# Routed experts computed on gathered tiles of 128 tokens instead of densely for every token

**Trace summary.** One profiled execution on the slowest core, in us unless ns is written; L12 is line 12 of the kernel. 1 busy time (PEld: TensorE's weight loads), 2 busy tenths in 40 slices (PEclk: granted clock), 3 DMA queues, 4 the chain that ended last, 5 costly groups with the idle time before them and its releaser, 6 DMA issues. The chain is left out here.

```text
span 1468.0 us, 19261 instructions
## 1 busy us (share of the span) xinstructions
PE 1252.4 (85%) x6866; PEld 1021.5 (70%) x6866; DVE 795.7 (54%) x1645; ACT 566.9 (39%) x1343; POOL 380.0 (26%) x365
## 2 busy tenths in 40 slices
PE   5889889788875899999999999999548999988535
PEld 5778788687864788888888888888435554544223
DVE  5567676685645344444443435333433666774577
ACT  4455464564533232323232332322025444443143
POOL 2133232331310122222212222212230424251124
PEclk9799999999996899999999999999659999988655
DMA  6000000000014302031130203030100000000002
GB/s 225 1 1 2 1 0 0 0 0 0 1 34 135 87 1 87 14 73 47 40 86 0 86 0 87 1 87 1 53 1 0 1 0 1 0 1 1 0 26 93
DMA packets 26295, 46.71 MB, mean 32 GB/s; under 512 B 1230, under 2 KB 11198, under 8 KB 26238
## 3 DMA queue, kind: packets, MB, share of 16 engines
q1 hardware_dynamic: 26238, 45.97, 10.7%
HBM read 41.64 MB, written 4.33 MB: 31 GB/s over the span
## 5 line engine op out<-in xcount | busy, mean ns | idle before, releaser
L1032 DVE TENSOR_TENSOR hid<-py,gated 128x512 f32<-128x512 f32 x120 | 82.9, 691 | 291.5 <-POOL gated L978 259.3
L954 ACT ACTIVATE gated<-pg 128x512 f32<-128x512 f32 x120 | 71.8, 598 | 362.5 <-PE pg L915 362.5
L978 POOL TENSOR_TENSOR gated<-gated,weight_all 128x512 f32<-128x512 f32 x96 | 124.2, 1294 | 298.7 <-ACT gated L954 297.3
L926 PEld LDWEIGHTS acc<-w2T,hidT 128*128 128x128 f32 x1440 | 188.1, 192 | 17.0 <-DVE hidT L1041 7.4
L926 PE MATMUL acc<-w2T,hidT 128*128 128x256 f32 x1440 | 193.8, 285 | 2.3 <-DVE hidT L1041 1.9
L915 PE MATMUL py<-xnT,w1T 128*128 128x512 f32 x720 | 191.3, 401 | 0.0
L915 PE MATMUL pg<-xnT,w1T 128*128 128x512 f32 x720 | 187.3, 396 | 0.0
L915 PEld LDWEIGHTS pg<-xnT,w1T 128*128 128x128 f32 x720 | 136.2, 189 | 32.1
L333 POOL TENSOR_TENSOR prob<-prob,row_inv 128x462 f32<-128x462 f32 (+1 forms) x96 | 82.3, 873 | 242.5 <-DVE row_inv L495 242.5
L915 PEld LDWEIGHTS py<-xnT,w1T 128*128 128x128 f32 x720 | 128.5, 191 | 21.7
L616 PE MATMUL score<-m,xnT 128*128 128x462 f32 (+1 forms) x576 | 136.0, 376 | 4.9 <-DVE u L508 3.9
(11 more groups left out here) (237 smaller groups left out, 1857.8 us busy)
## 6 DMA issues: line engine op xcount, KB each, us to landing
weight_all<-weight_rows SPq DMA_DIRECT2D x16, 1024.0 KB, 9.5
weight_all<-weight_rows SPq DMA_DIRECT2D x16, 512.0 KB, 9.8
x_res<-in_x SPq DMA_DIRECT2D x1, 4096.0 KB, 17.1
out<-x_res SPq DMA_DIRECT2D x8, 512.0 KB, 2.6
w1s<-in_L_ffn_W SPq DMA_DIRECT2D x4, 512.0 KB, 7.8
w2s<-in_L_ffn_W SPq DMA_DIRECT2D x2, 768.0 KB, 11.5
wqs<-in_L_xattn_Wq SPq DMA_DIRECT2D x1, 1024.0 KB, 10.6
wos<-in_L_xattn_Wo SPq DMA_DIRECT2D x1, 1024.0 KB, 13.1
```

The lines of the kernel that those rows point to most:

```text
L926: last = pe.matmul(acc[j // 2][:, (j % 2) * D:(j % 2 + 1) * D], hidT[c % 3][i][:, j * P:(j + 1) * P], g["w2T"][k][:, c, :], start=(c == 0 ...
L954: act.activation(gated[bank][:, :], pg[bank][:, :], ACT.Silu).then_inc(s["silu_done"], 1)
L978: gp.tensor_tensor(gated[bank][:, :], gated[bank][:, :], weight_all[:, c - SHARED, :], ALU.mult).then_inc(s["silu_weighted"], 1)
L1032: dve.tensor_tensor(hid[c % 3][:, :], py[bank][:, :], gated[bank][:, :], ALU.mult).then_inc(s["hid_done"], 1)
```

**Old kernel.**

- median of 3 runs: 1485.11 us
- profiled execution, its own time: 1469.86 us
- span of the profile: 1468.0 us
- busy: TensorE matmul (PE): 1252.4 us, 85%
- busy: VectorE (DVE): 795.7 us, 54%
- busy: ScalarE (ACT): 566.9 us, 39%
- busy: GpSimd (POOL): 380.0 us, 26%
- mean DMA rate: 32 GB/s

**Reference program.**

```python
scores = softmax(xf @ gate_w.T)                  # xf: layer-normed x, (T, 256)
top_vals, top_idx = top_k(scores, 2)
w_dense = zeros((T, E)).at[arange(T)[:, None], top_idx].set(top_vals)
h = einsum('td,ehd->teh', xf, W1)                # W1: (8, 384, 256)
y, g = split(h, 2, axis=-1)
eo = einsum('teh,edh->ted', y * silu(g), W2)     # W2: (8, 256, 192)
z = einsum('te,ted->td', w_dense, eo) + gated_mlp(xf, Ws1, Ws2)
```

**Modification.** The shared MLP stays as it was, 3 chunks per block. For the routed experts, each block's two choices per token become two row numbers in a table in DRAM (each expert has a region of 4096 rows; positions are counted by matmuls with a triangular matrix and a running base). GpSimd scatters the normalized rows of the block into the table, 8 indirect DMAs of 128 rows per block. When all blocks are done, the table is worked off in 71 tiles of 128 rows of one expert each (the most that 8192 rows and 8 experts can need). SyncE loads a tile, TensorE turns it, multiplies it by the expert's weights (chosen by a number read into a register), and the result is stored over the tile's rows in the table. The second attention gathers two rows per token, 8 indirect DMAs per block, and VectorE adds them to x with their weights. The table is zeroed by one DMA issued in the first weight stage. The weights come transposed in DRAM, so the expert layer's turning of weights on TensorE falls away; the routed weights are split during the blocks, by ScalarE and GpSimd. Loops in the expert layer are unrolled.

```diff
+                sp.dma_start(xd.rearrange("(p r) d -> p (r d)", p=P).rearrange("p (a z) -> p a z", z=ZERO),
+                             g["zeros"][:, :].unsqueeze(1).to_broadcast([P, ROWS * D // P // ZERO, ZERO])).then_inc(g["xd_zeroed"], 16)
...
+                sp.wait_ge(g["xd_zeroed"], 16)
...
-ROUTED = E * H2 // P
+UP = 2 * H2
 SHARED = NS * H2 // P
-HCH = SHARED + ROUTED
...
+REGION = T
+TILES_B = T * TOP_K // P + E - 1
+DUMMY_ROWS = (E - 1) * P
+ROWS = E * REGION + DUMMY_ROWS
...
-        def pe_block(pe, n, par, nxt):
-            for c in range(HCH):
-                if c + 2 < HCH:
-                    pe_up(pe, n, par, c + 2)
-                elif nxt:
-                    pe_up(pe, n + 1, 1 - par, c + 2 - HCH)
+        def pe_block(pe, n):
+            for c in range(SHARED):
+                if c + 2 < SHARED:
+                    pe_up(pe, n, c + 2)
+                elif n < LAST:
+                    pe_up(pe, n + 1, c + 2 - SHARED)
...
+        def pe_tile_transpose(pe, i):
+            pe.wait_ge(xt_in[i % XT_BUFS], 16 * (i // XT_BUFS + 1))
+            if i >= 2:
+                pe.wait_ge(s["xT_lo"], i - 1)
+            for dc in range(DC):
+                last = pe.transpose(xT_bank[i % 2][:, dc * P:(dc + 1) * P], xt[i % XT_BUFS][:, dc * P:(dc + 1) * P], g["ident"][:, :])
+            last.then_inc(s["xT_mm"], 1)
...
+        def pe_tile_up(pe, i, expert):
+            pe.wait_ge(s["xT_lo"], i + 1)
+            if i >= 2:
+                pe.wait_ge(s["tile_hid"], i - 1)
+            for q, (k, m) in enumerate(HI_LO_PASSES):
+                for dc in range(DC):
+                    last = pe.matmul(py[i % 2][:, 0:UP], xtT[i % 2][m][:, dc, :], w1[k][:, dc, ds(expert, 1), :].rearrange("p a h -> p (a h)"),
+                                     start=(q == 0 and dc == 0), stop=(q == 2 and dc == DC - 1))
+            last.then_inc(s["tile_up"], 1)
...
+        def pe_tile_hidden(pe, i):
+            pe.wait_ge(s["tile_hid"], i + 1)
...
+            pe.transpose(pg[i % 2][:, 0:P], tile_hid[i % 2][:, 0:P], g["ident"][:, :])
+            pe.transpose(pg[i % 2][0:REST, P:2 * P], tile_hid[i % 2][:, P:H2], g["ident"][:, :]).then_inc(s["hT_mm"], 1)
...
+        def pe_tile_down(pe, i, expert):
+            pe.wait_ge(s["hT_lo"], i + 1)
...
+            out = acc[i % 2][:, 0:D]
+            one = lambda tile, rows: tile[rows, ds(expert, 1), :].rearrange("p a d -> p (a d)")
+            whole, rest = slice(0, P), slice(0, REST)
+            pe.matmul(out, hTa[i % 2][0], one(w2a[0], whole), start=True, stop=False)
+            pe.matmul(out, hTa[i % 2][0], one(w2a[1], whole), start=False, stop=False)
+            pe.matmul(out, hTa[i % 2][1], one(w2a[0], whole), start=False, stop=False)
+            pe.matmul(out, hTb[i % 2], one(w2b[0], whole), start=False, stop=False)
+            pe.matmul(out, hTb[i % 2][rest, :], one(w2b[1], rest), start=False, stop=True).then_inc(s["y_mm"], 1)
...
+        def act_tile_split(act, i):
...
+                act.wait_ge(s["tile_up"], i - 1)
+            act.activation(xtT[i % 2][0], xT_bank[i % 2][:, 0:D].rearrange("p (c q) -> p c q", q=P), ACT.Copy).then_inc(s["xT_hi"], 1)
...
+        def act_tile_silu(act, i):
+            act.wait_ge(s["tile_up"], i + 1)
...
+            act.activation(tile_gated[i % 2], py[i % 2][:, H2:UP], ACT.Silu).then_inc(s["tile_silu"], 1)
...
+        def act_tile_hidden(act, i):
+            act.wait_ge(s["hT_mm"], i + 1)
...
+            act.activation(hTa[i % 2][0], pg[i % 2][:, 0:P], ACT.Copy)
+            act.activation(hTb[i % 2][0:REST, :], pg[i % 2][0:REST, P:2 * P], ACT.Copy).then_inc(s["hT_hi"], 1)
...
+        def dve_slots(dve, n):
+            step = lambda k: dve.wait_ge(s["slot_step"], SLOT_STEPS * n + k)
+            dve.wait_ge(s["rank_mm"], n + 1)
...
+            dve.tensor_tensor(pos[:, :, :], ranks[:, 0:TJ, :], base[:, :].unsqueeze(1).to_broadcast([P, TJ, E]), ALU.add).then_inc(s["slot_step"], 1)
...
+            dve.wait_ge(s["route_step"], ROUTE_STEPS * (n + 1))
+            dve.tensor_tensor(picked[:, :, :, :], pick[:, n, :, :, :], pos[:, :, :].unsqueeze(1).to_broadcast([P, TOP_K, TJ, E]), ALU.mult).then_inc(s["slot_step"], 1)
+            step(3)
+            dve.tensor_reduce(slot_f[:, :, :], picked[:, :, :, :], AX_X, ALU.add).then_inc(s["slot_step"], 1)
+            step(4)
+            dve.tensor_copy(g["slots"][:, n, :, :], slot_f[:, :, :]).then_inc(s["slot_step"], 1)
...
-        def sp_next(sp, n, first):
-
-            transposed, written, used = (v if isinstance(v, int) else sp.to_reg(v) for v in (n + 2, 16 * (n + 1), ROUTED * n))
-            sp.wait_ge(s["wT_ready"], transposed)
-            sp.dma_start(scratch, weightT[:, :]).then_inc(s["wT_out"], 16)
-            sp.wait_ge(s["wT_out"], written)
...
-            row, half = scratch.rearrange("(q e) t -> e q t", e=2), P // 2
-            for dst, e in ((weight_all[:, 0:ROUTED:3, :], 0), (weight_all[0:half, 1:ROUTED:3, :], 0),
-                           (weight_all[half:P, 1:ROUTED:3, :], 1), (weight_all[:, 2:ROUTED:3, :], 1)):
-                sp.dma_start(dst, row[e].partition_broadcast(dst.shape[0])).then_inc(s["w_all_in"], 16)
-
...
+        def dve_tile_split(dve, i):
+            dve.wait_ge(s["xT_hi"], i + 1)
+            dve.tensor_tensor(xtT[i % 2][1], xT_bank[i % 2][:, 0:D].rearrange("p (c q) -> p c q", q=P), f32(xtT[i % 2][0]), ALU.subtract).then_inc(s["xT_lo"], 1)
...
+        def dve_tile_product(dve, i):
+            dve.wait_ge(s["tile_silu"], i + 1)
...
+            dve.tensor_tensor(tile_hid[i % 2], py[i % 2][:, 0:H2], tile_gated[i % 2], ALU.mult).then_inc(s["tile_hid"], 1)
...
+        def dve_tile_hidden(dve, i):
+            dve.wait_ge(s["hT_hi"], i + 1)
+            dve.tensor_tensor(hTa[i % 2][1], pg[i % 2][:, 0:P], f32(hTa[i % 2][0]), ALU.subtract)
+            dve.tensor_tensor(hTb[i % 2][REST:P, :], pg[i % 2][0:REST, P:2 * P], f32(hTb[i % 2][0:REST, :]), ALU.subtract).then_inc(s["hT_lo"], 1)
...
+        def dve_tile_out(dve, i):
+            dve.wait_ge(s["y_mm"], i + 1)
...
+            dve.tensor_copy(yt[i % YT_BUFS], acc[i % 2][:, 0:D]).then_inc(s["y_out"], 1)
...
+        def gp_scatter(gp, n):
+            gp.wait_ge(s["slot_ready"], n + 1)
+            for k in range(TOP_K):
+                for j in range(TJ):
+                    gp.indirect_dma_start(out=xd, out_offset=bass.IndirectOffsetOnAxis(ap=g["slots"][:, n, k, j:j + 1], axis=0),
+                                          in_=xn[n % 2][:, j, :], in_offset=None).then_inc(scattered[n % 2], 16)
...
+        def gp_weights(gp, n):
+            gp.wait_ge(s["w_hi"], n + 1)
+            gp.tensor_tensor(piece(n, 1), staged(n), f32(piece(n, 0)), ALU.subtract).then_inc(s["w_lo"], 1)
...
+                def load(i):
+                    if i >= XT_BUFS:
+                        sp.wait_ge(s["xT_mm"], i - XT_BUFS + 1)
+                    row = sp.value_load(row_no[0:1, i:i + 1], min_val=0, max_val=ROWS - P)
+                    sp.dma_start(xt[i % XT_BUFS], xd[ds(row, P), :]).then_inc(xt_in[i % XT_BUFS], 16)
...
+                def store(i):
+                    sp.wait_ge(s["y_out"], i + 1)
+                    row = sp.value_load(row_no[0:1, i:i + 1], min_val=0, max_val=ROWS - P)
+                    sp.dma_start(xd[ds(row, P), :], yt[i % YT_BUFS]).then_inc(stored[i % YT_BUFS], 16)
...
+                for par in range(2):
+                    sp.wait_ge(scattered[par], SCATTER * (NBLK // 2))
+                sp.wait_ge(s["tr_mm"], DC * NBLK)
+                for i in range(XT_BUFS - 2):
+                    load(i)
+                for i in range(TILES_B):
+                    if i + XT_BUFS - 2 < TILES_B:
+                        load(i + XT_BUFS - 2)
...
+                for n in range(NBLK):
+                    pe_block(pe, n)
+                expert = [None] * TILES_B
...
+                def load(i):
+                    expert[i] = pe.value_load(expert_no[0:1, i:i + 1], min_val=0, max_val=E - 1)
...
+                for i in range(TILES_B):
+                    if i + 2 < TILES_B:
+                        load(i + 2)
+                        pe_tile_transpose(pe, i + 2)
+                    if i + 1 < TILES_B:
+                        pe_tile_up(pe, i + 1, expert[i + 1])
+                    pe_tile_hidden(pe, i)
+                    if i:
+                        pe_tile_down(pe, i - 1, expert[i - 1])
+                pe_tile_down(pe, TILES_B - 1, expert[TILES_B - 1])
...
+        def dve_combine(dve, n):
+            dve.wait_ge(gathered[n % 2], 16 * TOP_K * TJ * (n // 2 + 1))
+            for k, done in enumerate(("first_added", "both_added")):
+                if k:
+                    dve.wait_ge(s["first_added"], n + 1)
+                for j in range(TJ):
+                    last = dve.scalar_tensor_tensor(x_tile(n)(j), routed[n % 2][:, k, j, :], g["share"][:, n, k, j:j + 1], x_tile(n)(j), ALU.mult, ALU.add)
...
+        def gp_gather(gp, n):
```

(175 more changed lines are left out.)

602 lines of the change are left out of this document (349 added, 253 removed).

**Outcome.** Change in run time: -8.9%.

The changed kernel takes 1342.1 us in the median (1337.9 to 1353.9), the kernel before, timed beside it, 1475.6 us (1466.4 to 1490.7). The ratio is 0.911, with a 95% interval of 0.907 to 0.916: faster by about 133 us. The profiled execution took 1350.06 us itself, and its span is 1348.3 us.

What follows compares the result with a forecast made beforehand. TensorE was taken to bound the expert layer. Preparation 34, blocks 160, tiles 241, fill and drain 10, second attention 45 and clock 15 made 505 instead of 599 us, so 1391 us; 8 times in 10 between 1310 and 1475 us.

Steps and rivals of the forecast that it cites:

- preparation: Expert layer, before the blocks: about 20 of 54 us of weight turning goes; 34 us in the sum.
- eight blocks: Expert layer: 20 us per block, as turning x, gate, counting and scatter stand beside 3 chunks instead of 15; 160 us.
- tiles, with filling and draining: Expert layer, routed work: 71 tiles at 3.4 us, 241 us in all, plus 10 us to fill and drain.
- Removing the routed chunks from a stage that TensorE bounds: Expert layer: 96 routed chunks at 4.22 us go, 405 us; 24 chunks, 101 us, stay.
- The tile, 3.4 us: Routed tiles: 1.6 us matmuls, 0.8 us four transposes, 1 us register load and waits across engines.
- Scatters then fit beside a block: Blocks: eight indirect DMAs, at twice a plain issue, take 11 us and fit beside a block of 20 us.
- The lower clock: TensorE, no stage named: a less busy engine may be granted a lower clock; 15 us.
- The second attention's 45 us: Second attention: 24 gathers ahead of its first scores cost 30 us, adding of rows later 15 us.
- The way to the slower side: Indirect DMAs holding GpSimd 3 us or more, with 4.5 us tiles: kernel near 1650 us; chance of slower 0.13.

**Why the prediction was right.**

The main cause of the measured outcome: the dense kernel computed every routed expert on every row, 256 pieces of one expert on 128 rows, at 1.58 us each, 405 us of a stage in which TensorE was busy 541 of 545 us; the change computes 71 tiles at 2.43 us, 172.5 us. Of the 232 us between them it gives back some 107: the blocks fell by 358 us and not by 405 (sorting and scattering), and the second attention grew by 59.5 (gathering and adding). Another 10.6 us go to filling and draining the tiles. Against that the preparation, which has fewer weights to turn, is 22 us shorter. With 128 tiles instead of 71, and all else kept, the kernel took 1482.8 us against 1475.6 of the dense one: there is a gain only because few enough rows pass the routed experts.

The predicted 1390 us lay 48 us above the measured 1342.1. The prediction started from 1485.1 us for the kernel before, which took 1475.6 beside the changed one; its saving was 94 us and the measured one 133. It set its sum for the expert layer and what follows from it at 505 us; the two traces give 457. Term by term:

| term, us | predicted | measured |
|---|---|---|
| preparation | 34 | 28.0 |
| eight blocks | 160 | 186.8 |
| tiles, with filling and draining | 241 + 10 | 183.1 |
| more time in the second attention | 45 | 59.5 |
| lower TensorE clock | 15 | in the blocks |
| sum | 505 | 457.4 |

The mechanism was right and the time came inside the range, but the sum owes something to luck: terms taken too high (tile, preparation, a clock term counted apart) are 89 us too much, terms taken too low (blocks, second attention) 41 us too little.

- **Removing the routed chunks from a stage that TensorE bounds** was rightly priced. The chunks that went were on the path in full, since TensorE had no idle time there.
- **The tile, 3.4 us, was the mis-sized term**, and it is 68 us of error. The tile takes 2.43 us. That two of its parts, 1.6 us for the matmul columns at the dense rate and 0.8 us for four transposes, also add to 2.4 us is chance: by the starts of the matmuls the transposes take 0.33 us and the products 2.10, which is 0.46 above the dense rate. The third part, an estimated 1 us for loading registers and for waits across engines, is at most those 0.46 us. No idle time of TensorE shows in it: the stages of neighbouring tiles are interleaved in its program, and it is busy 176.2 of the tiles' 177.2 us. But a matmul's busy time contains what its pipeline waits for, and whether the 0.46 us come from addresses in registers or from short waits no run shows.
- **"Scatters then fit beside a block" failed.** A block took 23.3 us, not 20. With one scatter of eight it took 20.2 us. Eight scatters hold GpSimd for 10.1 us, and behind them in its queue stands the next block's normalisation, for which the other engines wait: VectorE waited for it 17.4 us in the blocks, with one scatter 2.2 us. GpSimd was busy half of the time only, but what stood behind the scatters in its queue came late. Half of those 3 us came through the clock: with eight scatters TensorE was granted 0.88, with one 0.98, and the same matmuls were busy 145.7 and 133.1 us.
- **The lower clock**, 15 us for a TensorE that is less busy, named no stage. It came in the blocks, at about that size: 12.6 us of busy time. The largest piece is behind the scatters of the first block, where TensorE stood idle for 10.27 us and was granted 0.50 for 17 us. The first attention also ran at a lower clock in the trace after (0.90 against 0.95) and was 16.6 us longer; that is not in the sum, and whether the change has to do with it is open.
- **What remains of a block above its matmuls**: with all scatters TensorE is idle 41 of 187 us in the blocks, and with one scatter 29 us, and nearly all of it ends with VectorE's part of the hidden units (38.3 and 26.0 us). VectorE's order holds the counting too, and it waits for GpSimd, which prepares weights; how much each of them makes was not tried.
- **The second attention's 45 us** were right in kind and low by 14.5. The split was not as forecast: 30 at the start and 15 later became 21.6 and 37.9. The gathers do not only delay the first scores; each block's eight stand in GpSimd's queue, and VectorE's wait for a factor from GpSimd grew from 6.7 to 24.6 us. With one gather of eight the kernel took 1311.1 us, with two additions of eight 1325.8, with both 1284.2, and in that last case the second attention was within 9 us of the dense kernel's. The two overlap in part: both reductions together took 51.0 us out of this attention, and each alone 24.9 and 14.4.
- **The way to the slower side**, an indirect DMA that holds GpSimd for 3 us or more, did not come: all 128 took 0.94 to 1.28 us. The estimate of twice a plain issue, 11 us for eight, was close to the 10.1 us measured.
- **The zeroing of the table**, 34.5 MB, was left out of the sum, and nothing speaks against that: with 13.5 MB zeroed instead the kernel took 1350.3 us, no less. A kernel without any zeroing was not run.

Two of VectorE's instructions inside the blocks grow while GpSimd subtracts weights: the comparison of the gate's values, first by itself and then beside a subtraction, and the shift for the normalisation (timeline after):

```profile
479.20 0.42 DVE L1091 TENSOR_TENSOR tie<-logit 128x256 f32<-128x256 f32 x1
...
633.73 4.71 POOL L1251 TENSOR_TENSOR w2Tb<-w_stage,w2Tb 128x1024 fp32r<-128x1024 f32 x2
635.33 3.41 DVE L1091 TENSOR_TENSOR tie<-logit 128x256 f32<-128x256 f32 x1
...
542.60 3.63 POOL L1251 TENSOR_TENSOR w1T<-w_stage,w1T 128x768 fp32r<-128x768 f32 x2
542.64 1.78 DVE L1078 SCALAR_TENSOR_TENSOR shift<-mean_var,rstd 128x4 f32<-128x4 f32 x1 [2.48 <-POOL rstd L57]
```

The comparison's 0.42 us became 3.41 us, and it ends at 638.74, just behind GpSimd's last weight at 638.44. That is the longest of eight: the two before GpSimd's first weight took 0.42 and 0.43 us, the others 0.69 to 3.41. The shift took 0.16 us in three blocks and 1.78 to 2.35 us in the five in which GpSimd's subtraction of weights began just ahead of it (the row at 542.60 holds two, of 1.8 us each), and ScalarE's normalisation waits for the shift. So part of a block's length is this contention; how much of it was not measured by a run. The page "SBUF — State Buffer" of the Trainium skill states it as a rule, in the section "Who interferes with whom": a VectorE instruction with two inputs in SBUF and a GpSimd instruction that reads SBUF shut each other out, and the loser stops. The trace agrees, in that both instructions end within 0.3 us of a subtraction's end.

**What to carry to other kernels.**

When a sparse path replaces a dense one in a stage that one engine fills, price a tile by that engine's work alone, without a term for other engines, where neighbouring tiles are interleaved in its program, but do not take the dense rate for granted: here a tile took 2.43 us, and its products 2.10 where the dense rate gives 1.64. Multiply by the real number of tiles, dummies included: the break-even here was near 128 tiles of a possible 256. Keep the doubts for the engine that issues the gathers and scatters: what counts is not its busy share but what stands behind them in its queue. Price the sorting and the adding back as stages of their own; here they took back 107 us of 232.

**What the runs showed of the hardware.**

- An indirect DMA of 128 rows of 1 KB through GpSimd is cheap and even: 0.96 us of GpSimd and one every 1.26 us, scatter and gather alike. The rows landed 2.4 us after the issue in a scatter and 2.8 us in a gather, in the median.
- With weights addressed through a register, 71 tiles left TensorE 1 us idle in 177. Yet the matmuls were further apart than the dense kernel's: in one tile the eleven products took 2.10 us by their starts, where 3584 columns at the dense rate make 1.64. What the difference comes from is open.
- TensorE's granted clock over the blocks was 0.88 or 0.89 in the six kernels with eight scatters per block and 0.98 in the one with a single scatter, though the matmuls were the same 785. What GpSimd does reached the matmul engine through idle time and then through its clock: behind the scatters of the first block TensorE stood idle for 10.27 us, and in the 17 us that began 2 us into that wait it was granted 0.50, the lower of its two levels.
- A transfer of 34.5 MB at about 326 GB/s (105.6 us) beside attention's matmuls: cutting it to 13.5 MB saved nothing (1350.3 us against 1342.1).
